# A graph kernel's edge records in ten bytes, their zero fill moved to another queue, and part of the one-hots moved from VectorE to ScalarE

### What is the reference?

```python
# layer 0: four times
n = act(x @ W + b) * rsqrt(max(sender_deg, 1))
n = segment_sum(n[src], dst) * rsqrt(max(receiver_deg, 1))
x = layernorm(x + n)
# layer 1: 90 relations
e = concat(z_src, z_e, z_dst) @ Wa.T
msg = einsum('ei,eio->eo', x[src], W_rel[edge_type]) * e
x = layernorm(x + segment_sum(msg, dst))
```

### What does the change do?

A group's record becomes ten bytes (eight source numbers and the row's number in two bytes) instead of nine floats of four bytes. The areas shrink from 65,536 to 64,000 rows, and the fill goes from twelve transfers on ScalarE's queue to ten on SyncE's, one behind each of the first ten record loads. VectorE, not GpSimd, now writes the row numbers, once ahead of the batches. In a batch ScalarE makes `oh_lo` for the first three spans as relu(1 - |n - value|); VectorE makes it for the last two, behind the places. TensorE sums the ranks of all five spans first, then the five tallies. Behind the batches the masks work on the smaller records.

```diff
+ACT_SPANS = 3
-WSHIFT = 65536.0
-AREA = 65536
+AREA = 64000
+WSHIFT = float(AREA)
-    RAWF = GE + 1
-    FILL_G = 41
-    FILLS = 12
+    RAWF = GE + 2
+    FILL_G = 150
+    FILLS = 10
-    group_raw = nc.dram_tensor("group_records", (SPARE + NREAL, RAWF), F32).ap()
+    group_raw = nc.dram_tensor("group_records", (SPARE + NREAL, RAWF), U8).ap()
...
# SyncE
-            batches(sp, span_records)
+            def records_and_fill(i, h):
+                span_records(i, h)
+                sp.dma_start(fill[:, bass.ds(i * 2 + h, 1), :, :].rearrange("p q r n -> p (q r) n"),
+                             zeros[:, None, :].to_broadcast((P, FILL_R, FILL_G * RAWF))).then_inc(s_fill, 16)
+            with sp.Fori(0, FILLS // 2) as i:
+                for h in HALVES:
+                    records_and_fill(i, h)
+            with sp.Fori(FILLS // 2, PIECES // 2) as i:
+                for h in HALVES:
+                    span_records(i, h)
+            span_records(PIECES // 2, 0)
...
# GpSimd
-            pool.wait_ge(s_stack, 16 * 6)
-            pool.iota(raw[:, :, :, GE], [[NGRP, NSUP], [1, SETS]], base=0, channel_multiplier=SETS,
-                      allow_small_or_imprecise_dtypes=True).then_inc(s_pool, 1)
-            pool.wait_ge(s_pool, 5)
             pool.wait_ge(s_fill, 16 * FILLS)
...
# VectorE, ahead of the batches
+            v.wait_ge(s_stack, 16 * 6)
+            link(v.tensor_copy(g_row_i, giota[:, :]))
...
# VectorE, a batch
+                v.wait_ge(s_ohlo, i * (2 * ACT_SPANS) + ACT_SPANS * h)
+                v.tensor_scalar(neg_lo, sd_lo[:, 0, 0:ACT_SPANS * SUP], -1.0, None, ALU.mult).then_inc(s_neg, 1)
...
                     mark_each(oh_w[:, j, :, :], hi_d[:, cols, :]).then_inc(s_ohw, 1)
-                    v.wait_ge(s_hd, i * TB + (m + 4))
-                    mark_each(oh_lo[:, m % 2, :, :], lo_d[:, cols, :]).then_inc(s_ohlo, 1)
...
                 link(v.tensor_copy(sk_d, wide(sk_i[:, :, None], 2)))
+                for j in range(ACT_SPANS, BSUP):
+                    m = 5 * h + j
+                    v.wait_ge(s_hd, i * TB + (m + 4))
+                    mark_each(oh_lo[:, m % 2, :, :], lo_d[:, j * SUP:(j + 1) * SUP, :]).then_inc(s_ohlo_v, 1)
...
# VectorE, behind the batches
-            link(v.tensor_tensor(turned_bits, turned_bits, mask_i[:, :, :, None].to_broadcast((P, TT, P, RAWF)),
-                                 ALU.bitwise_and))
...
+            link(v.scalar_tensor_tensor(out=row_no, in0=turned_raw[:, :, :, GE + 1], scalar=256.0,
+                                        in1=turned_raw[:, :, :, GE], op0=ALU.mult, op1=ALU.add))
+            link(v.tensor_tensor(row_no, row_no, kept, ALU.mult))
...
# ScalarE, ahead of the batches
-            for q in range(FILLS):
-                act.dma_start(fill[:, q, :, :], zeros[:, None, :].to_broadcast((P, FILL_R, FILL_G * RAWF))
-                              ).then_inc(s_fill, 16)
...
# ScalarE, a batch, between the ranks' copies and the copies of the scattered records
+                act.wait_ge(s_neg, i * 2 + (h + 1))
+                for j in range(ACT_SPANS):
+                    m = 5 * h + j
+                    act.wait_ge(s_hd, i * (2 * BSUP) + (m + 4))
+                    for k in range(SUP):
+                        last = act.activation(oh_lo[:, m % 2, k, :], iota_h[:, :], ACT.Abs,
+                                              bias=neg_lo[:, j * SUP + k:j * SUP + k + 1])
+                    last.then_inc(s_dist, 1)
+                    act.wait_ge(s_dist, i * (2 * ACT_SPANS) + (ACT_SPANS * h + j + 1))
+                    act.activation(oh_lo[:, m % 2, :, :], oh_lo[:, m % 2, :, :], ACT.Relu, bias=ones[:, 0:1],
+                                   scale=-1.0).then_inc(s_ohlo, 1)
...
# TensorE, a batch
                     last.then_inc(s_rb, 1)
-                    pe.wait_ge(s_ohlo, c + 1)
+                for j in range(BSUP):
+                    m = 5 * h + j
+                    if j < ACT_SPANS:
+                        pe.wait_ge(s_ohlo, i * (2 * ACT_SPANS) + (ACT_SPANS * h + j + 1))
+                    else:
+                        q = BSUP - ACT_SPANS
+                        pe.wait_ge(s_ohlo_v, i * (2 * q) + (q * h + j - ACT_SPANS + 1))
                     for k in range(SUP):
                         last = pe.matmul(tally, oh_lo[:, m % 2, k, :], oh_w[:, j, k, :], start=False, stop=False,
                                          skip_group_check=True)
```

More of the change, by code:

```diff
@@ L84, in build @@
     assert (SUP * P + WINDOWS * (GE - 1)) // GE <= NGRP and SLOTS == 32 and GE == 8 and SETS == 4
-    assert MOST_GROUPS + P <= AREA == WSHIFT and NREAL % P == 0 and TT * P * P <= AREA + NREAL and WSHIFT * (WINDOWS + 1) < BIG and TT * P < 1024 and NB <= 2 * P and NB % BUFS == 0
+    assert MOST_GROUPS + P <= AREA and AREA % P == 0 and NREAL < 65536 and 2 * NSUP < 256 and NGRP == 512 and NREAL % P == 0 and TT * P * P <= AREA + NREAL and WSHIFT * (WINDOWS + 1) < BIG and TT * P < 1024 and NB <= 2 * P and NB % BUFS == 0
     tab2 = nc.dram_tensor("node_relation_table", (P * WINDOWS * R, ROW2), F32).ap()
@@ L211, in build @@
         hi_d, lo_d, phi_d, sk_d = (carve(2 * PIECE, BF16).rearrange("p (k t) -> p k t", t=2) for _ in range(4))
+        neg_lo = carve(ACT_SPANS * SUP)
         vals = carve(3 * 2 * PIECE, BF16).rearrange("p (a k t) -> p a k t", a=3, t=2)
@@ L241, in build @@
         g_val = carve(BSUP * SETS).rearrange("p (s a) -> p s a", s=BSUP)
+        g_row_i = carve(SETS, I32)
+        g_row_lo = carve(SETS, I32)
+        g_row_hi = carve(SETS, I32)
         g_far = carve(BSUP * SETS).rearrange("p (s a) -> p s a", s=BSUP)
         area(AT_C, AT_C + C_W)
-        raw = carve(NSUP * SETS * RAWF).rearrange("p (s a f) -> p s a f", s=NSUP, a=SETS)
+        raw = carve(NSUP * SETS * RAWF, U8).rearrange("p (s a f) -> p s a f", s=NSUP, a=SETS)
         dst2 = carve(NSUP * 2 * SLOTS, BF16).rearrange("p (s v) -> p s v", s=NSUP)
@@ L252, in build @@
         lo_sb = carve(TT * GE * P, U8).rearrange("p (a k g) -> p a k g", a=TT, k=GE)
-        turned_raw = carve(TT * P * RAWF).rearrange("p (a g f) -> p a g f", a=TT, g=P)
-        kept_i = carve(TT * P, I32).rearrange("p (a g) -> p a g", a=TT)
-        mask_i = carve(TT * P, I32).rearrange("p (a g) -> p a g", a=TT)
+        turned_raw = carve(TT * P * RAWF, U8).rearrange("p (a g f) -> p a g f", a=TT, g=P)
+        kept = carve(TT * P).rearrange("p (a g) -> p a g", a=TT)
+        row_no = carve(TT * P).rearrange("p (a g) -> p a g", a=TT)
         spare = carve(TT * P).rearrange("p (a g) -> p a g", a=TT)
@@ L374, in build @@
         s_cnt_ps = sem("window_counts_in_psum")
-        s_srt_in = sem("sort_records_loaded")
+        s_srt_in = sem("sort_records_loaded_then_copied")
         s_srt_oh = sem("sort_onehots_made")
@@ L380, in build @@
         s_srt_free = sem("sort_tile_free")
-        s_srt_cp = sem("sorted_records_copied")
         s_key_st = sem("first_dst_loaded_then_stored")
@@ L431, in build @@
         s_ohw = sem("window_onehots_made")
-        s_ohlo = sem("source_onehots_made")
+        s_ohlo = sem("source_onehots_made_by_act")
+        s_ohlo_v = sem("source_onehots_made_by_dve")
+        s_neg = sem("source_numbers_negated")
+        s_dist = sem("source_distances_made")
         s_rb = sem("window_ranks_in_psum")
@@ L561, in _ @@
                 sp.dma_start(rec.rearrange("(p k) f -> p (k f)", p=P),
-                             rec_sorted.rearrange("(p k) f -> p (k f)", p=P)).then_inc(s_srt_cp, 16)
-                sp.wait_ge(s_srt_cp, 16)
+                             rec_sorted.rearrange("(p k) f -> p (k f)", p=P)).then_inc(s_srt_in, 16)
+                sp.wait_ge(s_srt_in, 16 * CHUNKS + 16)
             rec_spans = rec.rearrange("(s p k) f -> p s (k f)", p=P, k=SUP)
@@ L575, in span_records @@
                              zero_row[:, None, :].to_broadcast((P, ZR, ROWG))).then_inc(s_zero_rows, 16)
-            batches(sp, span_records)
+            fill = group_raw.rearrange("(p q r g) f -> p q (r g f)", p=P, q=FILLS, g=FILL_G)
+            fill = fill.rearrange("p q (r n) -> p q r n", r=FILL_R)
+            zeros = zero_row[:, :].bitcast(U8)[:, 0:FILL_G * RAWF]
+            def records_and_fill(i, h):
[9 more added lines that the diff above has]
+            span_records(PIECES // 2, 0)
             sp.dma_start(first[0:CP, :], rec.rearrange("(p q r) f -> p q r f", q=CQ, r=P)[:, :, 0, 1]
@@ L904, in _ @@
                 link(v.memset(seg_mask[:, s * WINDOWS:s * WINDOWS + 1], 0.0))
+            v.wait_ge(s_stack, 16 * 6)
+            link(v.tensor_copy(g_row_i, giota[:, :]))
+            link(v.tensor_scalar(g_row_lo, g_row_i, 255, None, ALU.bitwise_and))
+            link(v.tensor_scalar(g_row_hi, g_row_i, 8, None, ALU.logical_shift_right))
+            v.tensor_copy(raw[:, :, :, GE], g_row_lo[:, None, :].to_broadcast((P, NSUP, SETS)))
+            v.scalar_tensor_tensor(out=raw[:, :, :, GE + 1], in0=iota[:, 0:NSUP, None].to_broadcast((P, NSUP, SETS)),
```

(25 more changed lines are left out.)

### What did one profiled run look like?

How to read it: one execution, slowest core, us unless ns; L and a number is a source line. 1 busy time by engine, 2 the same in 40 slices (tenths; PEclk the granted TensorE clock), 3 DMA queues, 4 the chain that set the end, 5 groups by cost and what they waited for, 6 DMA issues and landing times.

```text
span 13356.7 us, 249717 instructions
## 1 busy us (share of the span) xinstructions
PE 5261.5 (39%) x79518; PEld 4408.0 (33%) x79519; DVE 8848.4 (66%) x10842; ACT 2458.2 (18%) x6330; POOL 6181.9 (46%) x6129
## 2 busy tenths in 40 slices
PE   0003333233465656555656565659222222222222
PEld 0003233232344544454445444542222222222221
DVE  2208999999898998899889998984333333333333
ACT  0000000000464136413651266112000000000000
POOL 4202223233674037502760177000777777777776
PEclk9855566565657975698569855985555555555555
DMA  9992111110577867786778777865000000000001
GB/s 278 293 264 57 48 45 53 40 53 20 198 264 276 301 230 263 270 295 235 263 265 301 243 262 256 306 241 205 7 7 7 7 7 7 7 7 7 7 7 8
DMA packets 782359, 1973.09 MB, mean 148 GB/s; under 512 B 190135, under 2 KB 467089, under 8 KB 781937
## 3 DMA queue, kind: packets, MB, share of 16 engines
q1 hardware_dynamic: 342800, 1236.56, 28.4%
q0 software_dynamic: 267184, 499.62, 11.8%
q10 hardware_dynamic: 172210, 234.42, 6.9%
HBM read 1089.71 MB, written 880.12 MB: 147 GB/s over the span
## 4 chain that ended last, share of the span: by engine, by line
DVE 28%; POOL 20%; issue 16%; DMA 12%; PE 11%; ACTq 8%; DVEq 3%; ACT 2%; POOLq 0%; SPq 0%
POOL arena L772 19%; DVE arena L1156 7%; ACTq L1292 7%; DMA edge_feature_rows<-arena,staged_to 6%; PE ps L1533 5%; DMA arena<-group_source_rows 4%; DVE arena L978 3%; DVE arena L980 3%; DVE arena L916 2%; DVEq L1168 2%; DVE arena L1145 2%; ACT arena L1341 2%; DMA arena<-node_relation_table,arena 2%; PE ps L1548 1%; PE ps L1549 1%
## 5 line engine op out<-in xcount | busy, mean ns | idle before, releaser
L772 POOL DMA_INDIRECT arena<-node_relation_table,arena x3180 | 3014.6, 948 | 1964.0 <-issue 1964.0
L1145 DVE TENSOR_SCALAR arena<-arena,pcol 128x3968 bf16<-128x3968 uint8 x572 | 2485.1, 4344 | 276.0 <-DMA arena<-group_source_rows 149.5
L760 POOL DMA_INDIRECT edge_feature_rows<-arena,staged_to x2288 | 2206.5, 964 | 815.7 <-issue 500.3
L1518 PE MATMUL ps<-arena 128*128 x18304 | 1687.1, 273 | 1221.2 <-ACT arena L1341 791.5
L1586 PE MATMUL ps<-arena 128*128 128x32 bf16 x19080 | 926.2, 194 | 3071.7 <-issue 2484.3
L1156 DVE TENSOR_TENSOR arena<-iota_h,block_dst 128x4096 bf16<-128x4096 bf16 x888 | 2030.7, 2287 | 134.9 <-issue 102.2
L1586 PEld LDWEIGHTS ps<-arena 128*128 128x128 bf16 x19080 | 838.8, 108 | 3159.9 <-issue 3158.9
L1518 PEld LDWEIGHTS ps<-arena 128*128 128x128 bf16 x18304 | 1370.4, 134 | 1538.3 <-issue 1532.3
L1533 PE MATMUL ps<-arena 128*128 128x98 bf16 x28416 | 1440.6, 207 | 1025.3 <-DVE arena L1156 939.5
L1341 ACT CAST arena<-ps 128x784 bf16<-128x784 f32 x2288 | 1840.9, 816 | 0.0
L1250 DVE COPY arena<-arena 128x15 int32 x212 | 40.4, 190 | 2677.4 <-DMA arena<-node_relation_table,arena 2677.4
(11 more groups left out here) (264 smaller groups left out, 5277.9 us busy)
## 6 DMA issues: line engine op xcount, KB each, us to landing
arena<-edge_feature_rows SPq DMA_DIRECT2D x888, 784.0 KB, 4.5
arena<-group_source_rows SPq DMA_DIRECT2D x572, 512.0 KB
group_records<-zero_row ACTq DMA_DIRECT2D x12, 19003.5 KB, 175.1
edge_feature_rows<-zero_row SPq DMA_DIRECT2D x25, 3920.0 KB
node_relation_table<-arena SPq DMA_DIRECT2D x98, 765.0 KB, 3.4
arena<-node_relation_table,arena POOLq DMA_INDIRECT x3180, 2.3
edge_feature_rows<-arena,staged_to POOLq DMA_INDIRECT x2288
arena<-in_edge_attr SPq DMA_DIRECT2D x25, 1000.0 KB, 13.6
```

The lines of the kernel that those rows point to most:

```text
L760: pool.indirect_dma_start(edge_rows, bass.IndirectOffsetOnAxis(ap=staged_to[:, par, j:j + 1], axis=0), got[:, par, j, :], None).then_inc(s ...
L772: pool.indirect_dma_start(rows2[:, h, u, :], None, tab2, bass.IndirectOffsetOnAxis(ap=staged[:, h, u:u + 1], axis=0)).then_inc(s_rows[h], 16)
L1145: v.tensor_scalar(oh_src[:, par, 0:most, 0:P], rows[:, 0:most, :], pcol1[:, 0:1], None, ALU.is_equal)
L1518: last = pe.matmul(ps[:, 2 * j + e // 4, e % 4 * FW:(e % 4 + 1) * FW], oh_src[:, par, j * GE + e, 0:P], xb[:, bass.ds(wins[j], 1), :].rear ...
```

### What were the times without the change?

| what | value |
|---|---|
| VectorE busy | 8848.4 us, 66% of the span |
| TensorE matmul, ScalarE, GpSimd busy | 39%, 18%, 46% |
| fill of `group_records` | 12 transfers of 19,003.5 KB |
| zero rows between the batches | 25 transfers of 3,920 KB |
| VectorE's one-hots (L916) | 500, 680.0 us |
| ScalarE, a cast of 128x784 from PSUM | 816 ns |
| ScalarE, a copy of 128x32, of 128x64, of 128x196 from PSUM | 190, 210, 320 ns |

### What happened to the run time?

Faster: a run takes 5.4% less time than it did.

The changed kernel takes 12,628.35 us (median of 2 runs, 12,627.01 to 12,629.7), a ratio of 0.9458 to before (95% interval 0.9417 to 0.9499): 723 us less. Its profiled execution has a span of 12,627.9 us, 728.8 us less than before.

A forecast was written before the change was run, and what follows sets the result against it. It took ScalarE's queue, issuing the fill until 1,018 us, then VectorE at 91.4 us a batch as bounds. Batches ending at 390 + 25 x 89 + 10 = 2,625 us, some 710 us earlier, gave 12,640 us (12,530 to 12,770, 8 in 10).

The forecast's parts named there:

- the fill held ScalarE until 1,018 us and through it the batches: Start: ScalarE's queue issues the zero fill until 1,018 us and can't yet read ranks out of PSUM.
- the pieces would run faster with DMA free: Ahead of the batches: 28 us a pair, pieces ending near 365 instead of 490 us, batches starting near 390.
- the fill between the batches would cost nothing: Between record loads: 6.3 MB a batch, moved in about 23 us at 272 GB/s, off the path.
- a batch would fall from 91.4 to 89 us: In each of 25 batches: VectorE loses 5.2 us of work, most of which turns into a wait.
- a wait for the ranks of about 2.6 us: VectorE's first loop and two steps last 12.2 us; TensorE's ranks with ScalarE's copy need 14.8 us.
- ScalarE's one-hots would take about 30 us: In a batch: 25 operations of some 0.25 us and one of 3.4 a span; VectorE's need some 45 us later.
- the one way to a slower kernel that was named: ScalarE's small operations taking 0.8 us each: kernel 13,390 us; chance of slower 0.01.
- The 119 us a batch forecast for that case: Length of a batch if each of ScalarE's small operations took 0.8 us.
- everything behind the batches is unchanged: After the batches: no change in time expected.
- 10 us had been allowed: End of the batches: the 10 us added to 390 + 25 x 89.
- the 2,625 us of the forecast: End of the batches: 390 + 25 x 89 + 10 us, against 3,340 us before.
- the 710 us that it gave: Whole gain: the batches end some 710 us earlier.

### Why was the prediction right?

The main cause: in the kernel before, ScalarE's queue was busy issuing the zero fill until 943 us and the two loads of x, stuck behind it, until 1,029 us. ScalarE runs its program in order, so it couldn't copy ranks out of PSUM before 1,031 us, and the 25 batches could not get going. With the fill moved to SyncE's queue, between the record loads, the batches start at 365 us instead of, in effect, 1,019 us: 654 of the 729 us between the two traces. Some 486 of the 654 are TensorE's wait for ScalarE's first copy; the other 165 or so come from the pieces ahead of the batches (the blocks of 16,000 edges that are turned into records), which no longer share DMA with the fill and take 25.3 us a pair instead of some 38. Both come with the move. This is shown: the kernel before with nothing changed but the queue of the fill, all 233 MB kept, takes 12,763 us in later runs, in which the kernel before takes 13,475 us: 712 us less.

Of the 837 us between the kernel before and the changed kernel in those later runs, 712 come with the move alone, 38 more with the smaller records and what goes with them (12,763 to 12,726 us, four runs each that lie within 5 and 11 us), and 87 with ScalarE's one-hots (12,726 to 12,638 us). The parts don't stand by themselves: the smaller records, with the fill left on ScalarE's queue and VectorE making all one-hots, bring 647 us, since ScalarE is through with the ten issues at 308 us and with x behind them at 359 us, before it has anything else to do. Either edit lifts most of the wait; together they can lift it only once.

The prediction, 12,640 us against 12,628 us measured, point by point:

- That the fill held ScalarE until 1,018 us and through it the batches: right, as above, but that the last 75 us of this were the first load of x, which waited behind the fill. By the Trainium skill ("Perfetto Trace Analysis", section "Per-engine timelines", on DMA instructions of the hardware queues) a sequencer is free for its next instruction only when all descriptors of the DMA have been generated; the trace agrees: behind a short first one, the kernel before has eleven issues of 73 to 98 us, each beginning where the one ahead ended. By "DMA: Bandwidth & Descriptors" of the Trainium skill, section "Issuing engines are not separate DMA queues", the time to initiate a DMA is "usually small relative to the DMA itself"; for these transfers the measurement says otherwise: the twelve took 930 us of the queue's time (13 to 943 us).
- That the pieces would run faster with DMA free: right, and the gain was a little larger than forecast: 25.3 us a pair where 28 were expected, so that the batches start at 365 and not 390 us.
- That the fill between the batches would cost nothing: nearly. In the changed kernel the first eight batches take 90.2 us each (in a later run of it), the others 88.8: some 11 us in all. With VectorE making all one-hots the same fill costs 2.4 us a batch.
- That a batch would fall from 91.4 to 89 us, because most of what VectorE saves turns into a wait for the ranks of about 2.6 us: the mechanism is right. The wait measured 3.2 us in the mean; TensorE's five ranks and the last copy had been put at 14.8 us from the start of VectorE's loop and took 16.0 us in the batch that starts at 455 us. A kernel in which VectorE's own two one-hots are moved into that wait takes 75 us less, 12,563 us. The size of the term was off in its start: 91.4 us was one batch, the mean was 91.83; so a batch saved 2.66 us by the traces and 3.5 us by the run that puts the one-hots back.
- That ScalarE's one-hots would take about 30 us and end ahead of VectorE's next need: 31 us (474.2 to 505.2), with 13.9 us to spare. So the one way to a slower kernel that was named, small operations of 0.8 us, didn't come up: 25 take 7.4 us. (The 119 us a batch forecast for that case are more than the other terms make: three times 25 x 0.8 + 3.4 us are 70 us, 25 us past the 45 us at hand, so some 114 us a batch.)
- That everything behind the batches is unchanged: not quite. The masks, VectorE's steps on the gathered records there, fell from 16.7 us (6.14, 1.30 and 9.25) to 8.4 us (0.84, 0.86, 0.83 and 5.85), 8 of the 11 us that the traces show there.

That the time came out within 12 us is in part luck, as two steps of the sum missed by some 20 us and nearly cancelled: the batches started 25 us earlier than forecast, but GpSimd's last twenty scatters go on to 2,620 us, 28 us behind the 25th batch (365 less 3 us for its first steps, and 25 x 89.2), where 10 us had been allowed. So the batches ended near the 2,625 us of the forecast, and with the masks the 710 us that it gave came out as 729 in the traces and 723 in the times.

### What carries over to other kernels?

A large fill or store belongs on a queue whose engine has nothing else to do until it is issued: look in the chain for queue rows of tens of microseconds (73 to 98 us here), and ask which later work of that engine stands behind them. Before shrinking such a transfer, try moving it; here the move alone brought 712 of 837 us and the bytes, once it was moved, 38. Without the move the bytes brought 647 us. And when work is taken off the engine that sets the pace, work out when its next input is there: here VectorE's saving came back as a wait of 3.2 us a batch, which another order of the same work filled.

### What did the runs show of the hardware that was not expected?

- A long issue on a queue need not be the price of the transfer that is issued; here it was that of the transfers ahead of it. Behind the fill, ScalarE's queue took 75 us to issue x's first load of 776 KB, where the first transfer of the fill, 19,003.5 KB with nothing ahead of it, took 0.5 us. With the same fill on SyncE's queue, one transfer a batch, a transfer of it took 8.8 us (median), and the load of 250 KB of records behind the first one 81 us.
- TensorE stops for 1 to 3 us inside a loop, with nothing that the profile shows to wait for, when a fill runs on DMA: 27 times (48.9 us) between 360 and 1,500 us with 246 GB/s moving, 12 times (23.9 us) between 400 and 1,100 us with the smaller fill, and not once between 1,100 and 2,200 us of the kernel before, at 49 GB/s. The changed kernel shows three such stops (1.7 us) between 400 and 1,100 us in one run and four (4.8 us) in another. That the program's instructions arrive by the same DMA engines (the profile lists a queue of kind "instruction") would explain it; this was not tried.
- The same fill ran at 272 GB/s in one profiled run of the kernel before and at 251 in another. The kernel before, with the fill on its path, moved by 123 us and the changed kernel by 10; from the first layer on both runs of before take 9,898 to 9,900 us. Why the rate differed is not shown.
- A scattered record of ten bytes costs GpSimd what one of 36 bytes did: a median of 1,040 against 1,048 ns for 128 of them.
- ScalarE's operation on 128 elements costs 296 ns in a row of 25 (7.40 us), where 3,200 elements cost 2,962 ns: by the larger one's rate of 0.93 ns an element, some 178 ns of each small one are not for elements. The Trainium skill ("Perfetto Trace Analysis", section "Optimizing Scalar/DVE Operations") has about 93 ns of engine-busy time for ScalarE on SBUF; the measurement here is about twice that, for an operation that also reads a bias for each partition from SBUF.
